# Row scales computed inside the stages, and TensorE multiplying the identity by itself at the start of each stage

**Profiler page.** The page is one execution under the profiler, slowest core; times in us unless marked ns, Lnnn a source line. Parts: engine busy times, 40 slices in busy tenths (PEclk is TensorE's granted clock), DMA queues, the critical chain, the costliest instruction groups (busy, mean ns, idle before and its releaser), DMA issues. The chain is left out here.

```text
span 2511.5 us, 54126 instructions
## 1 busy us (share of the span) xinstructions
PE 2208.8 (88%) x20912; PEld 1609.3 (64%) x20912; DVE 1816.2 (72%) x4448; ACT 1405.6 (56%) x2159; POOL 1122.2 (45%) x1165
## 2 busy tenths in 40 slices
PE   7957777777899899999999987999897889999979
PEld 4535565555798745565666655998576846666659
DVE  6666778778666687888888865896674757767756
ACT  4631122222343279999999985555213467777755
POOL 4338999994101176668766852000441022233220
PEclk9979999999899989999999999999998989999999
DMA  5555445553100112122122111000001000000002
GB/s 179 153 160 158 125 147 147 163 149 97 61 1 14 41 60 65 54 68 72 52 62 65 60 44 37 1 1 16 1 1 40 1 1 1 1 1 1 1 1 68
DMA packets 158718, 148.86 MB, mean 59 GB/s; under 512 B 21440, under 2 KB 141376, under 8 KB 155392
## 3 DMA queue, kind: packets, MB, share of 16 engines
q1 hardware_dynamic: 138704, 105.51, 14.3%
q0 software_dynamic: 3456, 23.07, 2.8%
q10 hardware_dynamic: 16304, 16.83, 2.2%
HBM read 100.51 MB, written 40.63 MB: 56 GB/s over the span
## 5 line engine op out<-in xcount | busy, mean ns | idle before, releaser
L1984 DVE TENSOR_SCALAR_CACHE_REDUCE a_dist<-a_ring 128x512 f32<-128x512 f32 x512 | 336.6, 687 | 82.4 <-PE a_ring L1558 65.9
L1940 POOL TENSOR_SCALAR a_dist<-a_dist,a_mq 128x512 f32<-128x512 f32 x512 | 350.7, 707 | 64.9 <-ACT a_mq L1877 64.9
L1867 ACT ACTIVATE a_pT<-a_psT 128x1024 f32<-128x1024 f32 x256 | 257.8, 1025 | 54.7 <-PE a_psT L1570 37.3
L1570 PE MATMUL a_psT<-ident,a_dist 128*128 128x128 f32 x2048 | 270.7, 277 | 15.8 <-ACT a_pT L1867 12.6
L1570 PEld LDWEIGHTS a_psT<-ident,a_dist 128*128 128x128 f32 x2048 | 235.1, 142 | 57.2 <-issue 35.6
L1861 ACT ACTIVATE a_dist<-a_dist 128x2048 f32<-128x2048 f32 x128 | 236.0, 1902 | 15.6 <-DVE a_dist L1984 12.4
L1558 PE MATMUL a_ring<-a_stack 102*128 102x512 bf16 x512 | 175.6, 393 | 6.1 <-DVE a_dist L1984 5.5
L3509 ACT ACTIVATE ds_wtm<-ds_wg,ds_par 128x256 f32<-128x256 f32 x64 | 29.1, 502 | 268.2 <-DVE ds_wg L3639 263.9
L1191 POOL TENSOR_TENSOR c_y<-c_prod 128x1024 f32<-128x1024 f32 x16 | 39.2, 2472 | 297.6 <-DVE c_prod L1229 297.6
L1583 PE MATMUL a_psO<-a_pT,a_va 128*32 128x512 f32 x1024 | 133.7, 603 | 5.5 <-ACT a_pT L1867 5.5
L392 ACT ACTIVATE f_h<-a_psT,bf_bias_h 128x512 f32<-128x512 f32 x64 | 44.1, 690 | 130.1 <-PE a_psT L331 130.1
(11 more groups left out here) (450 smaller groups left out, 6301.8 us busy)
## 6 DMA issues: line engine op xcount, KB each, us to landing
a_stack<-a_parts_dram SPq DMA_DIRECT2D x384, 64.0 KB
a_parts_dram<-a_parts SPq DMA_DIRECT2D x32, 384.0 KB, 2.4
bf_w<-in_up_w_dram POOLq DMA_DIRECT2D x10, 1024.0 KB, 8.4
bf_w<-in_down_w_dram POOLq DMA_DIRECT2D x10, 1024.0 KB, 8.8
ds_nbg<-tok_nbk ACTq DMA_DIRECT2D x128, 64.0 KB
feat_v<-di_part SPq DMA_DIRECT2D x16, 256.0 KB, 2.6
tok_nbk<-di_nbk SPq DMA_DIRECT2D x16, 256.0 KB, 3.0
feat_k<-di_part SPq DMA_DIRECT2D x16, 256.0 KB, 3.5
```

The costliest lines, as they stand in the source:

```text
L1570: last = turn(psT[:, u % 2, kb, q * P:(q + 1) * P], dist[:, g % 2, i, q, k * P:(k + 1) * P], core.ident[:])
L1867: a(pT[:, u // 2, u % 2], psT[:, u % 2], ACT.Exp).then_inc(exp_done, 1)
L1940: last = nc.gpsimd.tensor_scalar(d, d, -1.0, mq[:, g % 2, i, q:q + 1], ALU.mult, ALU.add)
L1984: ts(dist[:, gg % 2, i, q, :], ps[:], 1e-12, 3.0e38, ALU.max, ALU.min, accum_out=mq[:, gg % 2, i, q:q + 1]).then_inc(ring_out, 1)
```

**Starting point.**

| | before |
|---|---|
| time, median of 3 runs | 2524.91 us (2522.29 to 2529.4) |
| profiled execution | 2513.32 us, span 2511.5 us |
| TensorE (PE) busy | 2208.8 us, 88% |
| VectorE (DVE) busy | 1816.2 us, 72% |
| ScalarE (ACT) busy | 1405.6 us, 56% |
| GpSimd (POOL) busy | 1122.2 us, 45% |
| mean granted TensorE clock | 0.963 of full speed |

**Computes.**

```python
def _layernorm(x, axis=-1, eps=1e-05):
    m = jnp.mean(x, axis=axis, keepdims=True)
    v = jnp.var(x, axis=axis, keepdims=True)
    return (x - m) / jnp.sqrt(v + eps)
...
x = x + _L0_attn_a_ref(_layernorm(x, axis=-1), ...)   # delta-rule scan
x = x + _L0_ffn_ref(_layernorm(x, axis=-1), ...)      # feed-forward, 256 -> 1024 -> 256, GELU
x = x + _L0_attn_b_ref(_layernorm(x, axis=-1), ...)   # attention by distances, 16 heads
x = x + _L0_ffn_ref(_layernorm(x, axis=-1), ...)      # the same feed-forward
x = x + _L1_attn_a_ref(_layernorm(x, axis=-1), ...)   # long convolution
x = x + _L1_ffn_ref(_layernorm(x, axis=-1), ...)      # gated mixture of low-rank maps
x = x + _L1_attn_b_ref(_layernorm(x, axis=-1), ...)   # state-space block
x = x + _L1_ffn_ref(_layernorm(x, axis=-1), ...)      # the same mixture
```

**Change tried.** Four of the `row_scales` blocks go: the one after the attention (before the second feed-forward), and those before the first mixture, the state-space stage and the second mixture. The scales of tiles 0 to 27 (`early_scales`) are now made near the end of the stage before, those of tiles 28 to 31 (`late_scales`) by the next stage after its first normalisation. The state-space stage aggregates its statistics itself. The loads of the mixture's weights move to the start of the mixture stage. TensorE gets `keep_busy`: 8 products of the identity with itself at the start of each stage except the convolution, 8 more after the first transposes of the first mixture, and 10 at the end of the preparation of the feed-forward weights. The scales block ahead of the first feed-forward (`r1`) stays.

```diff
         return handle
+
+    def keep_busy(self, bank, count):
+
+
+        for _ in range(count):
+            self.nc.tensor.matmul(bank[:, 0:P], self.ident[:], self.ident[:], start=True, stop=True)
...
         nc.vector.scalar_tensor_tensor(core.shift[:], core.mv[:, :, 0], -1.0, core.rstd[:], ALU.mult, ALU.mult)
+
+
+class PartScales:
+
+
+
+    def __init__(self, core, tag, ctx, first, end):
+        self.core, self.first, self.end = core, first, end
+        self.mv_done = core.sem(f"{tag}_mv_done", ctx)
+        self.root_done = core.sem(f"{tag}_root_done", ctx)
+        self.rstd_done = core.sem(f"{tag}_rstd_done", ctx)
+        self.scaled = core.sem(f"{tag}_scaled", ctx)
+
+    def scalar(self, nc, act):
+        core, r = self.core, slice(self.first, self.end)
+        nc.scalar.activation(core.rstd[:, r], core.mv[:, r, 1], ACT.Sqrt, bias=core.eps[:]).then_inc(self.root_done, 1)
+
+    def vector(self, nc, dve):
+        core, r = self.core, slice(self.first, self.end)
+        dve.wait_ge(self.root_done, 1)
+        nc.vector.reciprocal(core.rstd[:, r], core.rstd[:, r]).then_inc(self.rstd_done, 1)
+        dve.wait_ge(self.rstd_done, 1)
+        nc.vector.scalar_tensor_tensor(core.shift[:, r], core.mv[:, r, 0], -1.0, core.rstd[:, r], ALU.mult,
+                                       ALU.mult).then_inc(self.scaled, 1)
+
+
+def early_scales(core, tag, ctx):
+    return PartScales(core, f"{tag}_early", ctx, 0, NT - TPB)
+
+
+def late_scales(core, tag, ctx):
+    return PartScales(core, f"{tag}_late", ctx, NT - TPB, NT)
...
             last.then_inc(row_done, 1)
+            pe.wait_ge(ev_done, NH // 2 - 1)
+            core.keep_busy(psT[0], 10)
...
-    def __init__(self, nc, core, bf, tag, tile, h_lo, psT, psH, psY, back=()):
-        self.nc, self.core, self.bf, self.back = nc, core, bf, back
+    def __init__(self, nc, core, bf, tag, tile, h_lo, psT, psH, psY, back=(), late=None):
+        self.nc, self.core, self.bf, self.back, self.late = nc, core, bf, back, late
         self.shared = len(psT) == 1
...
+        self.core.keep_busy(psT[0], 8)
         turn(0)
...
                 act.wait_ge(self.tr_done, KD * b)
+            if self.late is not None and b == B - 1 and j == 0:
+                act.wait_ge(self.late.scaled, 1)
             t = TPB * b + j
...
             normalize(0, j)
+        if self.late is not None:
+            self.late.scalar(nc, act)
         take_turned(0)
...
         dve.wait_ge(self.down_done, 2)
+        if self.late is not None:
+            self.late.vector(nc, dve)
         for b in range(B):
...
         ffn = FeedForward(nc, core, bf, tag, tile, bf.offset, [ps("psT0"), ps("psT1")], [ps("psH0"), ps("psH1")],
-                          [ps("psY0"), ps("psY1")], bf.back)
+                          [ps("psY0"), ps("psY1")], bf.back, late_scales(core, tag, ctx))
         beside.allocate(core, ctx)
...
-def mixture_stage(nc, core, mx, tag, beside=None, out=None):
+def mixture_stage(nc, core, mx, tag, beside=None, out=None, load=None):
...
         pair = psG[:, :, 0:2 * (ER + G)].rearrange("p g (t n) -> p g t n", t=2)
+        late = late_scales(core, tag, ctx)
+        early = early_scales(core, tag, ctx) if out is None else None
         block = ctx.enter_context(nc.Block())
...
             def _(sp):
+                load(sp)
                 beside.load(sp)
...
                     act.wait_ge(tr_done, KD * b)
+                if b == B - 1:
+                    act.wait_ge(late.scaled, 1)
                 for j in range(TPB):
...
             normalize(0)
+            late.scalar(nc, act)
             if beside is not None:
...
                 nc.scalar.activation(tgT_hi[:], psT[0][:], ACT.Identity).then_inc(tgT_done, 1)
+            if early is not None:
+                act.wait_ge(early.mv_done, 1)
+                early.scalar(nc, act)
...
+            core.keep_busy(psT[0], 8)
+            turn(0)
+            if load is not None:
+                core.keep_busy(psB[:, 0, 0, 0, :], 8)
             pe.wait_ge(mx.loaded, 64)
-            turn(0)
             for b in range(B + 1):
...
                     dve.wait_ge(bn_done, t + 1)
-                    nc.vector.bn_aggr(core.mv[:, t, :], core.bn[:, t, :])
+                    last = nc.vector.bn_aggr(core.mv[:, t, :], core.bn[:, t, :])
+                if TPB * (b + 1) == early.end:
+                    last.then_inc(early.mv_done, 1)
...
             rest_of_rows(0)
+            late.vector(nc, dve)
             if beside is not None:
...
                 rest_of_gated(b)
+            if early is not None:
+                early.vector(nc, dve)
             for h in range(2):
...
             sem("g_done"), sem("o_ps"), sem("xb_done"), sem("x_done"), sem("bn_done"))
+        early = early_scales(core, tag, ctx)
         block = ctx.enter_context(nc.Block())
...
                         normalize(i + 2)
+            act.wait_ge(early.mv_done, 1)
+            early.scalar(nc, act)
...
                     dve.wait_ge(bn_done, t + 1)
-                    nc.vector.bn_aggr(core.mv[:, t, :], core.bn[:, t, :])
+                    last = nc.vector.bn_aggr(core.mv[:, t, :], core.bn[:, t, :])
+                if tiles(i, b)[-1] + 1 == early.end:
+                    last.then_inc(early.mv_done, 1)
...
                         update(i - 2, 1)
+            early.vector(nc, dve)
             update(PAIRS - 1, 1)
...
         root_done, rstd_done, scaled, bn_done = sem("root_done"), sem("rstd_done"), sem("scaled"), sem("bn_done")
+        early = early_scales(core, tag, ctx)
         block = ctx.enter_context(nc.Block())
...
                 weights(end, 3, u)
+            act.wait_ge(early.mv_done, 1)
+            early.scalar(nc, act)
...
                 for t in range(TPB * b0, TPB * b1):
-                    nc.vector.bn_aggr(core.mv[:, t, :], core.bn[:, t, :])
+                    last = nc.vector.bn_aggr(core.mv[:, t, :], core.bn[:, t, :])
+                if TPB * b1 == early.end:
+                    last.then_inc(early.mv_done, 1)
...
             take_sums(end, 3)
+            early.vector(nc, dve)
             for kind, j in ending:
...
         yT_ps, yT_done, o_ps, x_done = sem("yT_ps"), sem("yT_done"), sem("o_ps"), sem("x_done")
+        late, early = late_scales(core, tag, ctx), early_scales(core, tag, ctx)
+        bn_done = sem("bn_done")
         block = ctx.enter_context(nc.Block())
...
+            core.keep_busy(psP[:, 0], 8)
             batches(front, back)
...
                     act.wait_ge(tr_done, b * KD)
+                if b == B - 1:
+                    act.wait_ge(late.scaled, 1)
                 for j in range(TPB):
...
                 normalise(0)
+                late.scalar(nc, act)
                 take_rows(0)
...
                 a(yr[:], ymv[:, :, 1], ACT.Sqrt, bias=core.eps[:]).then_inc(yroot_done, 1)
+                if not more:
+                    act.wait_ge(early.mv_done, 1)
+                    early.scalar(nc, act)
                 take_gated(1)
...
             heads = lambda tile: tile.rearrange("p (h q) -> p h q", h=HM)
+            late.vector(nc, dve)
             dve.wait_ge(loaded, 128)
...
                 dv = dv2[:, u]
+
+                def aggregate(n):
+                    dve.wait_ge(bn_done, TPB * (n + 1))
+                    for t in range(TPB * n, TPB * (n + 1)):
+                        last = nc.vector.bn_aggr(core.mv[:, t, :], core.bn[:, t, :])
+                    if TPB * (n + 1) == early.end:
+                        last.then_inc(early.mv_done, 1)
...
                             convolve(b + 1, 1 - u, c)
+                        elif c == 0:
+                            for n in range(B - 1):
+                                aggregate(n)
                 if more:
...
                     dve.wait_ge(x_done, at(TPB, j + 1))
-                    nc.vector.bn_stats(core.bn[:, t, :], core.X[:, t, :])
+                    nc.vector.bn_stats(core.bn[:, t, :], core.X[:, t, :]).then_inc(bn_done, 1)
+                    if not more and j == 0:
+                        early.vector(nc, dve)
+                if not more:
+                    aggregate(b)
...
                                      sel)
-            row_scales(nc, core, "r3", True)
             core.clear_semaphores()
...
         mx = MixtureWeights(nc, core)
-        row_scales(nc, core, "r5", True, lambda sp: mx.load(sp, weight_t, gate_t, u_t, v))
         sw = StateSpaceWeights(core, w_in, conv_w, conv_b, dt_bias, a_log, norm_w, w_out, upto)
-        mixture_stage(nc, core, mx, "m1", sw)
-        row_scales(nc, core, "r6", True)
+        mixture_stage(nc, core, mx, "m1", sw, load=lambda sp: mx.load(sp, weight_t, gate_t, u_t, v))
         state_space_stage(nc, core, "s1", sw)
-        row_scales(nc, core, "r7")
         mixture_stage(nc, core, mx, "m2", out=out)
...
```

**Outcome.** The kernel now needs 0.61% less time.

| | before | after |
|---|---|---|
| median of 8 runs each | 2521.86 us (2515.14 to 2540.35) | 2505.96 us (2502.61 to 2515.85) |
| profiled execution | 2513.32 us, span 2511.5 us | 2502.61 us, span 2500.8 us |
| TensorE busy | 2208.8 us | 2211.0 us |
| mean granted clock | 0.963 | 0.972 |

The ratio is 0.9939 with a 95% interval of 0.9913 to 0.9966, a gain of 0.61%. By the interval that is 8.6 to 21.9 us. The median lies 1 us under the lower end of the forecast range. The profiled execution of the kernel before lies 8.5 us under its median, that of the kernel after 3.4 us.

The account below looks back on a forecast made before the run. At the stage boundaries no engine is saturated: TensorE waits on a chain from statistics to copies. Removed blocks 7.1 us, less 2 for the preparation's filling, plus 6.5 by the clock: 11.6 us less, 2514 us, range 2507 to 2521.

Parts of the forecast that it names:

- the filling in the preparation: End of the weights' preparation: ten products after the sixteen of 3.57 us run past VectorE's last operation, plus 2 us.
- the removed blocks: Stage boundaries: 3.1 us second mixture, 1.6 state-space stage, 2.0 after the attention, 0.4 first mixture; together 7.1 us less.
- About half: Stage starts: shorter idle time and filling bring 6.5 us of some 12 us from 2.4 GHz everywhere, surest in second mixture.
- the two added square roots in the state-space stage: Late root's table load precedes the copies, early one holds VectorE's additions some 0.5 us; 1.6 of 2.5 us counted.
- The DMA of the first mixture's weights: First mixture: TensorE and ScalarE copies wait for the weights' DMA, issued at the same moment as before; only 0.4 us gained.
- The prediction's fear: Strongest contrary way: filling delays first transposes 1 us in five stages, clock rises no earlier, table loads eat the rest; 2526 us.

**Why the prediction missed its range by 1 us: right causes, terms and base off.**

**The main cause.** The gain of 0.61% (ratio 0.9939, 0.9913 to 0.9966) needs both parts of the change: the scales moved out of the separate blocks between the stages (the old blocks), and the filling, that is the products of the identity with itself that keep TensorE's clock up behind the shorter boundaries. With the scales moved and no filling the ratio was 0.9992 in one set of runs and 0.9978 in another; with the filling and the old blocks it was 1.0002; with both 0.9939. In the traces, from the end of the attention to the end of the program, the scales alone took 4.6 us off 963.0 us, the filling alone 1.7 us, both 12.95 us. Of the 13.65 us between the two traces from the preparation on, 8.1 us are the shorter boundaries and 5.5 us are what the clock gave less what the filling cost.

How the two need each other is seen at the start of the second mixture. With both, TensorE is idle 1.70 us, the filling takes 2.02 us beside a normalisation of 2.08 us and delays nothing, and the 16 gate products take 2.09 us. Without the filling the same products take 3.96 us (last stretch 72.8 us instead of 70.8). With the filling but the old block, TensorE is idle 4.77 us, the filling takes 3.25 us, the gates start 1.6 us later against the normalisation, and the 1.9 us that they win at the high clock only pay for that (75.5 us, where the kernel before had 75.3). With the filling put back in this stage alone the stretch was 70.8 us again. The Trainium skill, "TensorE: Matmul & The Clock Gate", Part 1 (The HAM clock gate), says that the array runs at 1.2 or 2.4 GHz according to how busy it has been of late. The granted clock in these traces agrees: 0.50 for the first products behind the old block, 1.00 in the 10 us that begin with the filling in the kernel after.

In the first mixture the filling waits out the DMA of the weights and costs nothing either: the first 16 gate products took 2.09, 2.02 and 2.09 us in three kernels with it and 3.86 and 3.69 us in two without, and this stretch 76.0 to 76.1 us against 77.2 to 77.3. So the filling's worth is shown for these two stages, 1.2 and 2.0 us. The times of whole kernels give it more: with the scales moved and the filling left out only in the preparation and the feed-forwards 2501.5 us, without any filling on the same chip 2511.0 us. Where the other 6 us lie, so far as they are not the spread of the runs, no pair of traces shows.

**The step that failed.** The causes named were the right ones; the sizes in the sum were not. The prediction put the clock at half of what a high clock at every stage's start would bring, 6.5 of some 12 us, took 2 us off for the filling in the preparation and set 7.1 us for the removed blocks: together 11.6 us. The traces of before and after differ by 13.65 us: 8.1 us for the removed blocks, and 5.5 us for clock and preparation where the prediction had 6.5 - 2 = 4.5. "About half" was too little behind the three boundaries from the first mixture on (2.2, 2.5 and 1.5 us, together 6.2 us of the 7.9 us that it counted there as the most) and too much in the second feed-forward, which with the convolution took 1.13 us less although its boundary alone was 2.49 us shorter. These shares are of one pair of traces: the state-space stage took 1.7 us more in another kernel with the same code there, and the second feed-forward with the convolution differed by up to 1.8 us in such kernels. The second thing that failed was the base.

**The number.** 2524.91 us, the median of three runs, less 11.6 us are 2513.3 us; the prediction wrote 2514. Eight runs put the kernel before at 2521.86 us. Of the 8 us between 2514 and 2506, 3.05 us are thus the base, 0.7 us the rounding, 2.05 us the terms (13.65 against 11.6), and 2.25 us are what the medians differ by more than the traces do, well inside the interval of 8.6 to 21.9 us. The range of 2507 to 2521 was too narrow for a base that was known to no better than its three runs' spread of 7 us. No one of these parts alone would have put the time outside the range; with the base of the eight runs and as much room below, it would have reached from 2504 us on.

**The removed scales: right, and a little too small.** The prediction counted 3.1 us before the second mixture, 1.6 before the state-space stage, 2.0 after the attention and 0.4 at the first mixture, 7.1 in all. The normalisations came 3.08, 2.26 and 2.49 us earlier (that of the state-space stage counted from the last copy `m_tgT_hi` of the first mixture, the others from the last addition to X), and the first gate products of the first mixture 0.31 us: 8.1 us. For the two added square roots in the state-space stage 0.9 us had been set aside, and 0.5 us after the attention. The early root in the first mixture held VectorE's last additions for 0.2 us, because its table load (1.28 us) ran on ScalarE while TensorE still worked. The late ones cost nothing that can be read: with the scales alone the first products stood 5.18 us behind the normalisation in the second feed-forward and 4.87 us in the state-space stage, before 5.18 and 4.88 us. The Trainium skill, "ScalarE: Activation LUTs", What ACT_TABLE_LOAD costs, gives some 1283 ns for such a load, and the trace has 1.28 us. The DMA of the first mixture's weights did hide that boundary's gain, as forecast: the normalisation came 2.44 us earlier and the gates 0.31.

**The filling in the preparation: about as dear as forecast.** The prediction added 2 us. The first normalisation came only 0.5 us later (11.74 us after the preparation's start instead of 11.23), but that mixes two things. The 16 tiny products ahead of the filling ran in 1.94 us instead of 3.57 in that execution, and they come before any filling has run, so the filling did not speed them up; as far as the runs show, it was luck. In two kernels without filling there and with these products in 1.96 and 2.03 us, the normalisation stood at 9.89 us; with filling, in three kernels, at 11.74 to 11.77 us. Like against like the filling cost 1.9 us. With the eight more at the start of the first feed-forward its first product was late by 2.2 us against the kernel before, and 3.6 us against these two. The high clock behind it gave most of that back: the copies of the second batch row stood 30.64 us after the preparation's start before, 30.67 us after, and 29.7 us in the two. Without the filling in the preparation and both feed-forwards the kernel kept all of its gain (ratio 0.9935, 0.9913 to 0.9957).

**The clock: near in the sum, no term by itself.** The prediction named the shorter idle time and the filling together for its 6.5 us, and that is what the runs show; what it did not see is that neither earns by the clock without the other. In the second mixture the shorter idle time alone left the gate products at the low clock, and the filling alone brought the high clock but cost as much in delay; of the whole kernel the filling alone took nothing off, where the sum's 6.5 - 2 us would have been 4.5. The prediction's fear that the filling delays the first transposes came true in both feed-forwards and in the state-space stage, where the first products came 1.0 to 1.7 us later behind the normalisation. It didn't turn the result, since the clock rose earlier for it. With four products instead of eight the time was the same (ratio 0.9943, 0.992 to 0.9965). In the state-space stage the small products then took 3.55 us instead of 1.92; in the second feed-forward the four lost nothing and saved 1.0 us of delay.

**What stays open.** In the second feed-forward and the convolution the scales alone lost what the boundary had won (369.3 us against 367.3 us before, TensorE busy 348.8 us instead of 343.3 for the same 2016 products), while another kernel with the same code there took 367.5 us. The change doesn't touch the convolution's products, and stretches at the low clock come and go there from trace to trace. Whether a stage's start moves them or they fall by chance isn't settled by single traces. Nor is the worth of the filling in the state-space stage: with it 437.1 and 438.8 us, without it 438.9 and 439.0 us.

**What to carry to other kernels.**

Products that only keep TensorE busy are worth something where the idle time ahead of them is short and the work that they wait out is at least as long as they are; behind the long idle time of the old block in the second mixture they ran slower and delayed the real work by about what the clock gave back. So first shorten the boundary (statistics of most rows in the stage before, of the last ones behind the next stage's start), and then fill it, and measure the two together: each alone showed little or nothing here. Look for what else holds the boundary before counting it, such as a weights' DMA that is issued at the same moment as before. And before a stretch is read as the effect of an edit, compare it between kernels whose code is the same there: here a cost of 1.9 us looked like 0.5 us because of a clock that was high by luck.

**What the runs showed of the hardware that was not expected.**

- Eight filling products of 128 x 128 in float32 are 16 matmul records and take 2.02 us at the high clock and 3.76 us at the low one.
- After the same 2.86 us without work in front of the state-space stage, the filling ran at the low clock in the kernel after (16 records in 3.76 us), began at the high one and fell in a kernel with the same code there (16 records in 2.76 us, with a granted clock of 1.00 in the first 0.8 us, 0.64 in the next and 0.50 after that), and ran at the high clock in a third with four products (8 records in 1.13 us). The idle time alone doesn't tell the clock that a stage begins with.
- The stretch ahead of any change took 641.85 to 656.72 us in seven profiled executions of the same code, about as much as the whole effect studied here.
